# Products one slot earlier and norms turned in halves, in a four-layer network of attentions and feed-forward parts

## The chip, the cores and the metric

The kernel runs on one core of a Trainium2 chip. The metric is device time in microseconds (us) of one execution, less is better; a kernel is run several times and the median counts. An engine works through its own queue in the order in which the program was written, and engines wait for one another with counters (semaphores). TensorE (PE) multiplies matrices into PSUM banks, VectorE (DVE) and ScalarE (ACT) read and write PSUM and SBUF, GpSimd (POOL) works in SBUF only, SyncE (SP) issues the transfers.

## The reference

`x` is 2 x 256 tokens of 512 numbers, `ctx` 2 x 512 tokens. Eight steps follow on one another, each added to `x` and each fed with the layer norm of `x`:

```python
x = x + _L0_xattn_ref(_layernorm(x), ctx, ctx, mask, ...)      # 32 heads of 128, rotary, 8 key/value groups
x = x + _L0_ffn_ref(_layernorm(x), w12, b12, w3, b3)           # silu(x1) * x2, then w3
x = x + _L1_xattn_ref(_layernorm(x), ctx, ...)                 # keys: ctx and x; 16 heads of 96, 4 groups
x = x + _L1_ffn_ref(_layernorm(x), ...)                        # base product and 8 weighted experts of rank 16
x = x + _L2_xattn_ref(_layernorm(x), ctx, ...)                 # keys: ctx and x; 32 heads of 128, 4 groups
x = x + _L2_ffn_ref(_layernorm(x), ...)                        # best 16 of 64 experts of rank 16
x = x + _L3_xattn_ref(_layernorm(x), ctx, ctx, ...)            # 32 heads of 16
x = x + _L3_ffn_ref(_layernorm(x), ...)                        # 8-bit rows, 512 to 2048 to 512
```

An attention is, per head, `softmax(q k^T * scale) v`, and the heads together times the output weights. Everything is float32.

## The kernel before

**Precision.** Products of float32 are made of two planes: a high one (rounded to fp32r) and a low one (the rest). `passes` (line 337) issues three matmuls for one product: high x high, low x high, high x low (lines 339 to 341). What comes out of a product and goes into another is rounded on ScalarE and the rest taken by a subtraction on VectorE (`hi_act`, `lo_dve`). Weights are split on GpSimd (`split`, lines 377 and 379).

**Attention.** The class `Attention` serves the first three attentions. Four query heads make a group: the first attention has 8 groups, the second 4, the third 8. A *score tile* is 128 queries of one head against all keys of one batch, and a group has 16 of them (`TILES`). The keys are 512 in the first attention and 512 + 256 = 768 in the second and third, whose own tokens are keys too. A *unit* is the two tiles of one head and batch; a group has 8.

All engines walk through *slots* `k`, one for each score tile. What they do in slot `k`, in the order of their queues:

- TensorE: `scores(k)`, six passes (three of 512 and three of 256 columns) into a buffer of which there are two in the second and third attention (`depth`), so that they wait for the counter `s_pb` of tile k-2; then, in some slots, `attend(u)`, the products of probabilities and values of a unit (18 passes of 256 columns into `ps_o`); then `project`, the *parts* of the jobs that the tables give to the slot. A job makes the queries, keys, values or a piece of the output product of some group, and has 4 parts (3 for outputs in the second attention), each of three passes.
- VectorE: `largest(k)`, the row maximum (line 1282); then the *last pass* over tile k-1, which takes the low half of the scaled probabilities and counts up `s_pb` (line 1327); then the reciprocal of the row sum (lines 1335 and 1337), the jobs that ended, and the low part of a unit's result (line 1361).
- ScalarE: the scaled probabilities of tile k-1 (line 1225), jobs, the exponential of tile k (line 1252), the high part of a unit's result (line 1265).
- SyncE: the *crossing* of tile k-1, a transposing DMA (line 1072), which `attend` needs for both tiles of its unit; and the values' crossing (line 1080).

**The tables.** `ORDER`, `FIRST`, `MIDDLE` and `LAST` say in which slots of a group the parts run ("o1@8" is all parts in slot 8, "K1@2,2,3,3" two each in slots 2 and 3; capitals are keys and values of the own tokens, whose parts are half as wide). In the third attention's middle groups an even slot has four parts and an odd slot two; in its last group all parts stand in even slots, and likewise in the second's. `unit_at(k)` says which unit's products run in slot k: unit u in slot 2u + 5, an odd slot.

**Norms.** `Norm` number 1, 3 and 5 follow the first, second and third attention (`halves`). The first two row tiles of 128 tokens (half 0) are scaled while the attention ends; `dve_stats(1)` and, after GpSimd's power of -1/2, `dve_scale(1)` do the other two. TensorE turns each tile as it comes, column block `d` into bank `d`, so that each of the four banks is full only after the last tile; then `turn_act` and `turn_dve` make the two planes `xT`, bank by bank, and the next step's first product begins.

## Time and profile before

| | us |
|---|---|
| median of 3 runs | 1876.07 (1874.48 to 1881.0) |
| profiled execution | 1874.18 |
| its span | 1872.4 |
| TensorE busy | 1749.7 (93%) |
| TensorE weight loads | 1418.2 (76%) |
| VectorE busy | 1426.5 (76%) |
| ScalarE busy | 1048.8 (56%) |
| GpSimd busy | 886.8 (47%) |

The profile is of one execution, with times from the span's start. "PEclk" is the granted clock of TensorE as a share of 2.4 GHz. A row of the timeline has the start, the length, engine, line, operation, what is written and read, and, in brackets, the idle time before it and what ended it. Matmuls overlap, so the time that one takes is read from start to start, not from its length. On the page's chain of waits TensorE has 59% of the span, VectorE 19%.

### The profile page before, as it was taken

The numbers are of one execution on the slowest core, as the hardware profiler recorded it, in microseconds if no ns is written. First come the engines' busy times: TensorE is split into PE (matmuls) and PEld (weight loads), VectorE is DVE, ScalarE is ACT, GpSimd is POOL, SyncE is SP. The second block draws the span as 40 slices with busy tenths as digits, with TensorE's granted clock in tenths as the row PEclk, the third lists the DMA queues.
The fourth block names the chain that finished last, engine by engine and source line by source line (L and its number), as shares of the span: only waits on it lengthen the run. The fifth ranks groups of instructions, "written<-read, shape, count | busy, mean of one in ns | idle before, by whom it ended". The sixth has DMA issues, their size and how long they took to land.

```text
span 1872.4 us, 28955 instructions
## 1 busy us (share of the span) xinstructions
PE 1749.7 (93%) x9892; PEld 1418.2 (76%) x9892; DVE 1426.5 (76%) x3036; ACT 1048.8 (56%) x1999; POOL 886.8 (47%) x863
## 2 busy tenths in 40 slices
PE   6899999999888999979899999999989999998988
PEld 5677777787677788867788888888767778776755
DVE  6787888878777887756777778778864687777898
ACT  5766677667135565622656556556631487775333
POOL 6776776774732222053534444343347441333762
PEclk9999999999998999989999999999999999999999
DMA  5756756566418998851788878889762100120110
GB/s 183 147 105 147 139 116 143 133 114 124 116 39 162 203 202 166 154 124 47 141 172 175 157 164 187 160 172 186 148 144 88 46 19 6 51 87 29 68 46 23
DMA packets 524177, 226.13 MB, mean 121 GB/s; under 512 B 493696, under 2 KB 503168, under 8 KB 516736
## 3 DMA queue, kind: packets, MB, share of 16 engines
q1 hardware_dynamic: 524032, 224.28, 55.4%
q8 instruction: 81, 1.33, 0.3%
q14 instruction: 64, 0.52, 0.1%
HBM read 97.08 MB, written 5.24 MB: 55 GB/s over the span
## 4 chain that ended last, share of the span: by engine, by line
PE 59%; DVE 19%; issue 7%; ACT 5%; POOL 5%; DMA 4%; SPq 2%; POOLq 0%; DVEq 0%; ACTq 0%
PE ps_t L339 8%; PE ps_t L340 7%; PE ps_t L341 7%; PE ps_s L339 7%; PE ps_s L341 6%; PE ps_s L340 6%; PE ps_o L1900 3%; PE ps_o L339 3%; PE ps_o L340 3%; PE ps_o L341 3%; PE ps_t L1931 3%; ACT ps_s L1252 2%; PE ps_s L1886 2%; DVE l_q_lo L1002 2%; DVE nmax L1282 2%
## 5 line engine op out<-in xcount | busy, mean ns | idle before, releaser
L1252 ACT ACTIVATE ps_s<-ps_s,nmax 128x768 f32<-128x768 f32 (+1 forms) x320 | 252.4, 789 | 332.9 <-DVE nmax L1282 244.5
L1225 ACT ACTIVATE l_ab<-ps_s,rinv 128x768 f16<-128x768 f32 (+1 forms) x320 | 260.8, 815 | 73.3 <-DVE rinv L1337 59.2
L1327 DVE SCALAR_TENSOR_TENSOR l_ab<-ps_s,rinv,l_ab 128x768 f16<-128x768 f32 (+1 forms) x320 | 289.1, 903 | 1.1 <-ACT l_ab L1225 0.7
L1282 DVE TENSOR_REDUCE nmax<-ps_s 128x1 f32<-128x768 f32 x192 | 183.5, 956 | 126.6 <-PE ps_s L341 126.1
L339 PE MATMUL ps_o<-l_pt,l_v 128*128 128x256 f16 (+1 forms) x832 | 230.9, 278 | 15.1 <-DMA l_pt<-l_ab 5.5
L340 PE MATMUL ps_o<-l_pt,l_v 128*128 128x256 f16 (+1 forms) x832 | 229.5, 276 | 0.0
L341 PE MATMUL ps_o<-l_pt,l_v 128*128 128x256 f16 (+1 forms) x832 | 229.5, 276 | 0.0
L339 PE MATMUL ps_s<-l_k_hi,l_q_hi 128*128 128x512 f32 (+3 forms) x512 | 187.0, 365 | 24.1 <-DVE l_ab L1327 18.5
L377 POOL TENSOR_TENSOR wo_hi<-raw_big,one 128x512 fp32r<-128x512 f32 (+2 forms) x100 | 103.6, 1036 | 196.8 <-PE ps_t L341 120.3
L340 PE MATMUL ps_s<-l_k_lo,l_q_hi 128*128 128x512 f32 (+3 forms) x512 | 180.3, 352 | 0.0
L341 PE MATMUL ps_s<-l_k_hi,l_q_lo 128*128 128x512 f32 (+3 forms) x512 | 179.9, 351 | 0.0
L377 POOL TENSOR_TENSOR wq_hi<-raw_big,one 128x512 fp32r<-128x512 f32 (+1 forms) x100 | 101.4, 1014 | 136.2 <-DMA raw_big<-in_l_wq 64.2
L339 PEld LDWEIGHTS ps_s<-l_k_hi,l_q_hi 128*128 128x128 f32 (+1 forms) x512 | 96.7, 189 | 63.7 <-DVE l_ab L1327 32.2
L379 POOL TENSOR_TENSOR wq_lo<-raw_big,wq_hi 128x512 fp32r<-128x512 f32 (+1 forms) x100 | 129.5, 1295 | 7.8
L683 POOL TENSOR_TENSOR w_raw<-w_raw,w_row 128x512 f32<-128x512 f32 x32 | 41.0, 1282 | 192.6 <-DMA w_raw<-in_f_w 192.6
L2039 DVE TENSOR_TENSOR l_pt_lo<-ps_t,l_pt_hi 128x512 fp32r<-128x512 f32 x128 | 88.4, 691 | 49.6 <-ACT l_pt_hi L1973 47.0
L379 POOL TENSOR_TENSOR wo_lo<-raw_big,wo_hi 128x512 fp32r<-128x512 f32 (+2 forms) x100 | 120.6, 1206 | 7.8
L1279 DVE CUSTOM_DVE_ANT_0 ps_s<-ps_s,l_mask 128x512 f32<-128x512 f32 x128 | 88.7, 693 | 44.6 <-PE ps_s L341 44.4
L339 PE MATMUL ps_t<-xT_hi,wq_hi 128*128 128x512 f32 (+1 forms) x296 | 117.2, 396 | 3.9 <-DVE xT_lo L2156 2.7
L339 PEld LDWEIGHTS ps_o<-l_pt,l_v 128*128 128x128 f16 (+1 forms) x832 | 87.2, 105 | 43.8 <-issue 31.0
L340 PE MATMUL ps_t<-xT_lo,wq_hi 128*128 128x512 f32 (+1 forms) x296 | 111.0, 375 | 0.0
L341 PE MATMUL ps_t<-xT_hi,wq_lo 128*128 128x512 f32 (+1 forms) x296 | 110.6, 374 | 0.0
(386 smaller groups left out, 4953.0 us busy)
## 6 DMA issues: line engine op xcount, KB each, us to landing
raw_big<-in_l_wq SPq DMA_DIRECT2D x18, 1024.0 KB, 5.8
raw_big<-in_l_wo SPq DMA_DIRECT2D x18, 1024.0 KB, 6.0
w_raw<-in_f_w SPq DMA_DIRECT2D x32, 256.0 KB, 3.6
raw_big<-in_f_w SPq DMA_DIRECT2D x7, 1024.0 KB, 4.9
raw_kv<-in_l_wkv SPq DMA_DIRECT2D x12, 512.0 KB, 6.7
l_pt<-l_ab SPq DMA_TRANSPOSE x320, 3.7
raw_f<-in_f_w SPq DMA_DIRECT2D x4, 1024.0 KB, 4.8
w_nat<-in_f_w1n SPq DMA_DIRECT2D x16, 256.0 KB, 3.8
```

The source lines that it names most:

```text
L339: pe.matmul(o, a[0], b[0], start=start, stop=False)
L340: pe.matmul(o, a[0], b[1], start=False, stop=False)
L341: return pe.matmul(o, a[1], b[0], start=False, stop=stop)
L377: pool.tensor_tensor(hi, w, one[0:parts, 0:1].to_broadcast([parts, cols]), ALU.mult).then_inc(w_rdy[role], 1)
L379: pool.tensor_tensor(lo, w, hi.bitcast(F32), ALU.subtract).then_inc(w_rdy[role], 1)
L1225: e.activation(sp.ab[:, (k - 1) % 3, 0, :], self.scores_out(k - 1), ACT.Copy, scale=rinv[:, i:i + 1]).then_inc(s_pa, 1)
L1252: e.activation(self.scores_out(k), self.scores_out(k), ACT.Exp, bias=nmax[:, i:i + 1], scale=-1.0 if l.rope else 1.0, accum_out=rsum[:, i: ...
L1279: e.tensor_tensor_reduce(out=o, in0=o, in1=sp.mask[:, 2 * b + qt, :], scale=-1.0, scalar=F32_MAX, op0=ALU.add, op1=ALU.min, accum_out=nmax ...
L1282: e.tensor_reduce(nmax[:, i:i + 1], o, AX.X, ALU.max, negate=True).then_inc(s_max, 1)
L1327: e.scalar_tensor_tensor(out=b, in0=self.scores_out(t), scalar=rinv[:, i:i + 1], in1=a, op0=ALU.mult, op1=ALU.subtract).then_inc(s_pb, 1)
L1900: mm = e.matmul(ps_o[:, 0:SQ], l3v[blk % 2][:, k, g * P:(g + 1) * P], l3pt[u % 2][y][:, k, :], start=g == 0 and k == 0 and y == 0, stop=g ...
L2039: e.tensor_tensor(pt[1], ps_t[p % 2][:, :].rearrange("p (k q) -> p k q", q=P), pt[0].bitcast(F32), ALU.subtract).then_inc(s3["tlo"], 1)
```

## The change

Two things change, and no arithmetic with them.

- **Products.** In the second and third attention `unit_at` has a lag of four slots instead of five: unit u's products run in slot 2u + 4, an even slot, and with them ScalarE's and VectorE's reading of `ps_o`. The first attention keeps five. The tables stay.
- **Norms 1, 3 and 5.** A bank now holds two column blocks of one half (256 tokens) instead of one block of all 512. ScalarE and VectorE make the planes of half 0 as soon as its two tiles are turned; on VectorE that stands ahead of the scaling of half 1. The first product of the step behind is cut in two: what needs half 0 only is issued between the turning of tiles 1 and 2 (`f0_early`, `f1_early`, `f2_early`), the rest after the norm.

```diff
@@ Norm.dve
                     self.dve_stats(e, link, 1)
+                    if self.i == 7:
+                        self.dve_scale(e, 1)
+                        f3_norm_dve(e, link)
+                        return
+                    self.half_lo(e, 0)
                     self.dve_scale(e, 1)
-                    if self.i == 7:
-                        f3_norm_dve(e, link)
-                    else:
-                        turn_dve(e, self.c.g, self.c.hi, xT, self.banks)
+                    self.half_lo(e, 1)
                     return
@@ Norm
+            def pe(self, e, early=None):
+                if self.halves and self.i != 7:
+                    for t in range(TT):
+                        half = t // 2
+                        e.wait_ge(s_xn, TT * self.i + t + 1)
+                        for d in range(DK):
+                            mm = e.transpose(self.half_bank(half, d // 2)[:, d % 2, t % 2 * P:t % 2 * P + P],
+                                             xn[:, t, d * P:(d + 1) * P], ident[:, :])
+                            if t % 2 and d % 2:
+                                mm.then_inc(g_full, 1)
+                        if t == 1:
+                            early(e)
+                    return
@@ Norm.act
+                elif self.halves:
+                    for half in range(2):
+                        for p in range(2):
+                            hi_act(e, self.half_planes(half, p)[0], self.half_bank(half, p), self.c.g + 2 * half + p)
@@ Attention
             def unit_at(self, k):
 
-                return (k - 5) // 2 if k % 2 and 0 <= k - 5 < self.N else None
+                lag = 5 if self.l.rope else 4
+                return (k - lag) // 2 if k % 2 == lag % 2 and 0 <= k - lag < self.N else None
@@ the step after norm 1 (those after norms 3 and 5 likewise)
+        def f0_half(e, half):
+            o = ring_of(0, c0)
+            for d in range(DK):
+                half_turned(e, c0, half, d)
+                mm = passes(e, o[:, half * SQ:(half + 1) * SQ], planes(W["q"], slice(None), d, slice(0, P)),
+                            planes(xT, slice(None), d, slice(half * SQ, (half + 1) * SQ)), d == 0, d == DK - 1)
+            return mm
+
+        def f0_early(e):
+            e.wait_ge(w_rdy["q"], 8 * c0.q + 8)
+            take_bank(e, 0, c0)
+            f0_half(e, 0)
...
+            f0_half(e, 1).then_inc(g_full, 1)
```

TensorE's queue in the third attention's fifth group, slots 12 and 13, before. `ps_s<-l_k,l_q` are score passes, `ps_t<-xT,wq` parts of a query job, `ps_o<-l_pt,l_v` products of a unit; left out are the other passes of each run (6 score passes, 12 of four parts, 6 scores, 18 products, 6 of two parts).

```order
L339 MATMUL ps_s<-l_k_hi,l_q_hi 128x512
...
L339 MATMUL ps_t<-xT_hi,wq_hi 128x512
...
L339 MATMUL ps_s<-l_k_hi,l_q_hi 128x512
...
L339 MATMUL ps_o<-l_pt,l_v 128x256
...
L339 MATMUL ps_t<-xT_hi,wq_hi 128x512
...
```

The same two slots of the change (6 scores, 18 products, 12 of four parts, 6 scores, 6 of two parts):

```order
L339 MATMUL ps_s<-l_k_hi,l_q_hi 128x512
...
L339 MATMUL ps_o<-l_pt,l_v 128x256
...
L339 MATMUL ps_t<-xT_hi,wq_hi 128x512
...
L339 MATMUL ps_s<-l_k_hi,l_q_hi 128x512
...
L339 MATMUL ps_t<-xT_hi,wq_hi 128x512
...
```

The products moved from the slot with two parts to the slot with four.

The end of the third attention on TensorE, before: from the second last unit's products through two parts of the third output job, the last unit's, and the norm (`wo` are output parts; 18 products, 18 passes of six parts, 18 products, 6 of two parts).

```order
L339 MATMUL ps_o<-l_pt,l_v 128x256
...
L339 MATMUL ps_t<-wo_hi,l_q_hi 128x512
...
L339 MATMUL ps_o<-l_pt,l_v 128x256
...
L339 MATMUL ps_t<-wo_hi,l_q_hi 128x512
...
L478 MATMUL ps_s<-ident,xn 128x128 x3
```

The same place of the change, from the last unit's 18 products on (24 passes of eight parts; the norm's turning, 12 passes of the router's first half, the turning of the second half):

```order
L339 MATMUL ps_o<-l_pt,l_v 128x256
...
L339 MATMUL ps_t<-wo_hi,l_q_hi 128x512
...
L492 MATMUL ps_s<-ident,xn 128x128 x8
L339 MATMUL ps_t<-xT_hi,wkv_hi 64x256
...
L492 MATMUL ps_s<-ident,xn 128x128 x2
L492 MATMUL ps_t<-ident,xn 128x128 x2
```

The last products moved ahead of six parts, and a half of the next step's first product into the norm.

VectorE's queue at norm 1, before, and then of the change:

```order
L413 TENSOR_SCALAR veps<-mv 128x2
L418 TENSOR_SCALAR xn<-x,mv,rstd 128x512 x2
L528 TENSOR_TENSOR xT_lo<-ps_s,xT_hi 128x512 x3
L528 TENSOR_TENSOR xT_lo<-ps_t,xT_hi 128x512
```

```order
L413 TENSOR_SCALAR veps<-mv 128x2
L561 TENSOR_TENSOR xT_lo<-ps_s,xT_hi 128x2x256 x2
L418 TENSOR_SCALAR xn<-x,mv,rstd 128x512 x2
L561 TENSOR_TENSOR xT_lo<-ps_s,xT_hi 128x2x256
L561 TENSOR_TENSOR xT_lo<-ps_t,xT_hi 128x2x256
```

Half of the low planes moved ahead of the scaling of the second half.

## Rows read from the trace of the kernel before

**Rows 1.** Windows: first, middle, last groups of second, then third attention.
```profile
core 0: us, PE busy (x) PEld busy (x) DVE busy (x) ACT busy (x) POOL busy (x), PEclk, DMA share, GB/s
549.73:615.84 66.11, 57.61 (x337) 49.97 (x336) 47.71 (x95) 38.98 (x67) 18.68 (x24) 0.92 0.73 144
615.84:755.40 139.56, 133.61 (x817) 114.38 (x817) 114.65 (x226) 79.51 (x139) 38.75 (x48) 1.00 0.90 185
755.40:812.66 57.26, 54.88 (x336) 45.49 (x336) 45.11 (x90) 36.38 (x63) 11.07 (x15) 1.00 0.83 158
882.66:942.26 59.60, 53.89 (x317) 44.07 (x316) 43.65 (x88) 37.60 (x64) 25.19 (x25) 0.97 0.70 124
942.26:1327.71 385.45, 382.07 (x2323) 324.86 (x2322) 295.68 (x579) 231.04 (x396) 163.48 (x145) 1.00 0.84 170
1327.71:1382.18 54.47, 51.85 (x308) 40.57 (x307) 41.90 (x78) 33.00 (x56) 15.29 (x19) 1.00 0.83 158
```

**Rows 2.** Timeline, third attention, fifth group: an even and an odd slot.
```profile
1183.88 0.39 PE L339 MATMUL ps_s<-l_k_hi,l_q_hi 128*128 128x512 f32 x1
...
1184.91 0.40 PE L339 MATMUL ps_t<-xT_hi,wq_hi 128*128 128x512 f32 x1
...
1185.99 1.01 DVE L1327 SCALAR_TENSOR_TENSOR l_ab<-ps_s,rinv,l_ab 128x768 f16<-128x768 f32 x1
...
1187.66 0.39 PE L339 MATMUL ps_s<-l_k_hi,l_q_hi 128*128 128x512 f32 x1
...
1188.69 0.28 PE L339 MATMUL ps_o<-l_pt,l_v 128*128 128x256 f16 x1
...
1190.59 0.48 PE L339 MATMUL ps_t<-xT_hi,wq_hi 128*128 128x512 f32 x1
...
1192.05 0.39 PE L339 MATMUL ps_s<-l_k_hi,l_q_hi 128*128 128x512 f32 x1
```

**Rows 3.** Timeline, third attention, last group.
```profile
1354.99 0.50 PE L339 MATMUL ps_s<-l_k_hi,l_q_hi 128*128 128x512 f32 x1
...
1356.34 0.96 DVE L1282 TENSOR_REDUCE nmax<-ps_s 128x1 f32<-128x768 f32 x1
...
1357.21 1.01 DVE L1327 SCALAR_TENSOR_TENSOR l_ab<-ps_s,rinv,l_ab 128x768 f16<-128x768 f32 x1
...
1358.28 0.50 PE L339 MATMUL ps_s<-l_k_hi,l_q_hi 128*128 128x512 f32 x1 [0.58 <-DVE l_ab L1327]
...
1359.43 0.28 PE L339 MATMUL ps_o<-l_pt,l_v 128*128 128x256 f16 x1
...
1361.57 0.51 PE L339 MATMUL ps_s<-l_k_hi,l_q_hi 128*128 128x512 f32 x1
```

**Rows 4.** Waits of TensorE, whole span: us in total, times, longest.
```profile
PE ps_s L339 <- DVE l_ab L1327: 18.5, 26, 1.6
```

**Rows 5.** Timeline, third attention, first group, slots 4 and 5.
```profile
897.72 1.80 SPq L1080 DMA_TRANSPOSE l_v<-l_vab  x1
...
903.60 0.39 PE L339 MATMUL ps_o<-l_pt,l_v 128*128 128x256 f16 x1 [2.65 <-DMA l_v<-l_vab]
```

**Rows 6.** Timeline, end of the third attention.
```profile
1385.30 2.39 SPq L1072 DMA_TRANSPOSE l_pt<-l_ab  x1
...
1391.12 0.27 PE L339 MATMUL ps_o<-l_pt,l_v 128*128 128x256 f16 x1 [0.35 <-issue]
...
1394.33 0.50 PE L339 MATMUL ps_t<-wo_hi,l_q_hi 128*128 128x512 f32 x1 [1.08 <-DVE l_q_lo L1361]
```

**Rows 7.** Timeline, step behind norm 1: first pass, first reading of its bank.
```profile
490.21 0.76 PE L339 MATMUL ps_s<-xT_hi,wq_hi 128*128 128x512 f32 x1 [0.86 <-DVE xT_lo L528]
...
494.95 0.69 ACT L1476 ACTIVATE f_e<-ps_s,f_nb 128x512 f32<-128x512 f32 x1 [4.15 <-PE ps_s L341]
```

**Rows 8.** The crossings' tile, whole span: from issue to landing.
```profile
DMA to landing us min/median/max: 3.0/3.7/8.8
```

**Rows 9.** Windows: the first products of the third attention.
```profile
903.60:907.10 3.50, 3.50 (x19) 2.52 (x19) 0.07 (x1) 0.00 (x0) 2.21 (x2) 0.53 0.83 169
```

More of the change, by code:

```diff
@@ L471, in pool, with half_lo, half_planes, half_bank @@
                     e.wait_ge(s_xn, TT * (self.i + 1))
-            def pe(self, e):
+            def half_lo(self, e, half):
+                for p in range(2):
+                    lo_dve(e, *self.half_planes(half, p)[1::-1], self.half_bank(half, p), self.c.hi + 2 * half + p)
+            def half_planes(self, half, p):
+                return [a[:, 2 * p:2 * p + 2, half * SQ:(half + 1) * SQ] for a in xT]
+            def half_bank(self, half, p):
+                return self.banks[2 * half + p].rearrange("p (d t) -> p d t", d=2)
+            def pe(self, e, early=None):
[11 more added lines that the diff above has]
+                    return
                 if self.halves:
@@ L497, in act, with half_turned @@
                     f3_norm_act(e)
+                elif self.halves:
+                    for half in range(2):
+                        for p in range(2):
+                            hi_act(e, self.half_planes(half, p)[0], self.half_bank(half, p), self.c.g + 2 * half + p)
                 else:
                     turn_act(e, self.c.g, self.c.hi, xT, self.banks)
+        def half_turned(e, c, half, d):
+            e.wait_ge(g_free, c.g - 4 + 2 * half + d // 2 + 1)
         def split_context(e, b):
@@ L1384, in take_bank, with token_gemm @@
             return ring[r]
-        def token_gemm(e, n, c, a, b, kts, width=512):
+        def token_gemm(e, n, c, a, b, kts, width=512, begun=0):
             for t in range(TT):
-                o = take_bank(e, n + t, c)
+                o = ring_of(n, c) if t == 0 and begun else take_bank(e, n + t, c)
                 for k in kts:
-                    if c is c1:
-                        turned(e, c, k, n + t)
+                    if t == 0 and k < begun:
+                        continue
+                    if c is c1 and n == 0 and t % 2 == 0:
+                        half_turned(e, c, t // 2, k)
                     mm = passes(e, o[:, 0:width], a(k, t), b(k), k == kts[0], k == kts[-1])
@@ L1452, in f0_pe @@
                     n = 2 * j + (role == "o")
+                    if n == 0:
+                        continue
                     o = take_bank(e, n, c0)
                     for d in range(DK):
-                        turned(e, c0, d, n)
                         mm = passes(e, o, planes(W[role], slice(None), d, slice(j * P, (j + 1) * P)),
@@ L1522, in program, with f1_early @@
         s_f1h = sem("f1_experts_weighted")
+        def f1_early(e):
+            e.wait_ge(w_rdy["kv"], 8 * (c1.kv + 1))
+            o = take_bank(e, 0, c1)
+            for k in range(DK - 1):
+                half_turned(e, c1, 0, k)
+                passes(e, o[:, 0:256], xT_of(k, 0), planes(W["kv"], slice(None), k, slice(0, 256)), k == 0, False)
         def f1_pe(e):
-            e.wait_ge(w_rdy["kv"], 8 * (c1.kv + 1))
-            token_gemm(e, 0, c1, xT_of, lambda k: planes(W["kv"], slice(None), k, slice(0, 256)), range(DK), 256)
+            token_gemm(e, 0, c1, xT_of, lambda k: planes(W["kv"], slice(None), k, slice(0, 256)), range(DK), 256, begun=DK - 1)
             e.wait_ge(w_rdy["q"], 8 * (c1.q + 1))
@@ L1593, in f2_pool, with f2_half, f2_early @@
             split_all(e, "o", c2.o + 1, c2.g + 9)
-        def f2_pe(e):
-            e.wait_ge(w_rdy["kv"], 8 * (c2.kv + 1))
-            for d in range(DK):
-                turned(e, c2, d)
-                mm = passes(e, ps_t[0][0:64, :], planes(W["kv"], slice(None), d, slice(0, 64)),
-                            planes(xT, slice(None), d, slice(None)), d == 0, d == DK - 1)
-            mm.then_inc(s_f2r, 1)
+        def f2_half(e, half):
+            for d in range(DK):
+                half_turned(e, c2, half, d)
+                mm = passes(e, ps_t[0][0:64, half * SQ:(half + 1) * SQ], planes(W["kv"], slice(None), d, slice(0, 64)),
+                            planes(xT, slice(None), d, slice(half * SQ, (half + 1) * SQ)), d == 0, d == DK - 1)
+            return mm
+        def f2_early(e):
+            e.wait_ge(w_rdy["kv"], 8 * (c2.kv + 1))
+            f2_half(e, 0)
+        def f2_pe(e):
+            f2_half(e, 1).then_inc(s_f2r, 1)
             o = take_bank(e, 0, c2)
@@ L2482, in _ @@
             a0.pe(e, norms[0].pe)
-            norms[1].pe(e)
+            norms[1].pe(e, f0_early)
             f0_pe(e)
@@ L2487, in _ @@
             a1.pe(e)
-            norms[3].pe(e)
+            norms[3].pe(e, f1_early)
             f1_pe(e)
@@ L2492, in _ @@
             a2.pe(e)
-            norms[5].pe(e)
+            norms[5].pe(e, f2_early)
             f2_pe(e)
```

## The prediction

> **What bounds the kernel now.** I began with the windows by stage [rows 1]. In the six middle groups of the third attention (385 us, a fifth of the span) the matrix engine is busy for 382 us, VectorE for 296 us, and the DMA engines run at 0.84; the second attention's middle groups look alike. TensorE's queue sets the time there, and there is little idle time to win back: in the whole kernel the score passes wait 18.5 us for VectorE's last pass over a tile [rows 4]. A reader should see there that a gain can only come from the seams, and that an edit which makes TensorE wait inside a slot has nothing to hide behind.
>
> Then I took one pair of slots apart [rows 2]. A slot is one score tile. Six score passes take 1.03 us (1183.88 to 1184.91; I call this S), the four projection parts of the even slot 2.75 us (to 1187.66), so a part is 0.69 us. The odd slot has S, then the products of a unit (18 passes, 1188.69 to 1190.59, 1.90 us: A), then two parts with the change of bank, 1.46 us. Even 3.78, odd 4.39, the pair 8.17 us.
>
> The third view is the floor under a slot. The score passes of tile k wait until VectorE's last pass over tile k-2 is done, and in VectorE's queue that pass stands behind the maximum of tile k-1. So from the first score pass of k-1 to that of k there must pass: S, the maximum, the last pass. Rows 2 give its length without a wait: passes start at 1183.88, the last pass ends at 1185.99 + 1.01 = 1187.00, so 3.12 us and with the release 3.17. Rows 3 show it as the bound: in the last group the score passes start at 1354.99, 1358.28 and 1361.57, 3.29 us apart, whether two parts or a unit's products lie between, and the one at 1358.28 begins right at the end of VectorE's pass (1357.21 + 1.01). The 0.12 us more than 3.17 is the restart after a wait (S takes 1.15 us from 1358.28 to 1359.43). **Every slot costs the larger of its TensorE work and 3.17 us.**
>
> **The change, part by part: the products one slot earlier.** Nothing is added or removed; 18 passes move from each odd slot to the even one ahead. But the odd slots were balanced by them: the even slots carry four parts, the odd ones two in the middle groups and none in most of the first and last ones. Without A, an odd middle slot has 1.03 + 1.37 = 2.40 us of work under a floor of 3.17 us, and the even one 1.03 + 1.90 + 2.84 + 0.12 (restart) = 5.89. The new pair is 9.06 us against 8.17. The same with an odd slot that has no parts: 9.06 against 3.78 + 3.2 or so. With three parts in the even slot 8.37, with two 7.68.
>
> By groups, against the windows [rows 1]:
> - Third attention, middle: of a group's 8 pairs 6 become 9.06 and 2 (with narrower parts in the even slot) 8.38, 71.1 us; six groups 426.8 against 385.5: **+41.4**. The old window holds 6.8 us beyond its own regular pairs (four of 8.17, two of 7.50, two of 7.72 a group); half of that I let survive: +3.4.
> - Third, last group: six pairs of 8.37, two of 7.68, 65.6 against 54.5: **+11.1**.
> - Second, last group: three of 9.06, five of 8.37, 69.0 against 57.3: **+11.8**.
> - Second, middle: a group has two pairs with three parts in both slots, whose odd slot (3.09) nearly fills the floor; six of 9.06 and two of 8.37, two groups 142.2 against 139.6: **+2.6**. The old window has waits of its own there, which the longer even slots cover.
> - Third, first group: four pairs at the end go from about 7.1 to 9.06 (+7.8), one thin pair +0.3, and the values. Those are crossed by a DMA issued at 897.72, and the first unit's products wait for them until 903.60 [rows 5]. That time doesn't move, but the products now stand ahead of the fifth tile's passes instead of behind them. From 903.6: the products (3.5 us, since the granted clock is 0.53 there, the lower level of 1.2 GHz [rows 9]), two parts' worth of own keys, 1.4, then tile 5 and its floor, so tile 6 starts near 911.7 where the products ended at 907.1: +4.6. Together **+12.6**.
> - Second, first group: four pairs +0.9, the thin pair +0.4, the same values wait up to 4.6: **+8**.
>
> Sum inside the two attentions +87.5, with the surviving waits +90.9. Bounds: if the restart costs nothing (0.12 a pair over 92 pairs) and no values wait adds anything, +70; if the waits survive whole and the values cost 5 in each, +95.
>
> **The tails.** In the third attention the last tile's crossing is issued at 1385.30, and TensorE fills the time with six parts before the last products at 1391.12; after them only two parts remain, from 1394.33 [rows 6]. Now the products stand ahead of the six parts (they are queued behind a DMA wait) and nothing fills the wait of about 6 us. Afterwards come products, six and two parts, 1.9 + 5.5 us at the full clock, near 7 to 10 with some of it at half, so the end comes 3 to 6 us later; VectorE is late there anyway with its scaling of the norm, which takes 2 back. **+3.5** (0 to +6). In the second attention the last products come ahead of their parts in both kernels: 0.
>
> **The norm halves.** Three norms (after each of the first three attentions). Before, all four row tiles must be scaled and turned before the first rounding pass. Now the first half is rounded and its low part taken while TensorE and VectorE wait for the reciprocal root, and the first passes of the next product run then. The work is the same: two copies and two subtractions of 512 columns a half, 24 passes of 256 columns for 12 of 512. The row to read is the stretch from 490.21, the first pass, to 494.95, where ScalarE has its first full bank [rows 7]: 4.7 us at half and then full clock, of which the half of the passes goes ahead. Against it, the scaling of the second half waits some 0.7 us for the two early subtractions. Bounds a norm: 0 to 2 us; I take 1, nearer to the low end, as the second half's turning, rounding and subtracting remain in a row. **-3** (-6 to 0).
>
> Sum: 87.5 + 3.4 + 3.5 - 3 = +91. On the profiled execution (1874.2, span 1872.4) that is 1965; it lies 1.9 under the median, so 1967 against the median of 1876.1.
>
> **The rivals.**
> *The clock falls in the empty odd slots.* In the last groups and the third attention's first one some 22 odd slots have TensorE idle for 3.17 - 1.03 - 0.1, 2 us in each 8 to 9. The rows show that an idle stretch of 2.65 us [rows 5] was followed by 3.5 us with a granted clock of 0.53 [rows 9], where the same products took 3.5 instead of 1.9 us; waits of 0.6 us in the last group were followed by nothing. 2 us lies nearer to the first. Each fall costs about 1.6 us; if most of 22 slots pay it, +25 (up to +35): 1992.
>
> *The crossings come too late.* An odd tile's last pass to its unit's products was 0.66 + 4.39 + 3.78 + 1.03 = 9.9 us (the rest of its even slot, an odd one, an even one and S); now it is 5.89 - 3.12 + 3.17 + 1.15 = 7.1. Landing takes 3.7 us in the median, 8.8 at most [rows 8], and the sync queue sometimes is behind with other issues. If one in ten of the 96 units waits 1.5 us: +14, 1981. For it speaks DMA at 0.90 in the second attention; against it that half the landings are at 3.7.
>
> *Not slower: VectorE takes the last pass first.* In the long even slot VectorE and ScalarE run dry, so that tile k's probabilities are scaled well before tile k+1's scores. If the last pass of k were then done ahead of the maximum of k+1, the odd slot would cost its work of 2.40, the pair stay at 8.17, and the norms' 3 and some 6 of old waits in the second attention's middle groups would be won: 1867. It decides from a floor of 2.40 us or less. Against it: the edit leaves the order in which VectorE's instructions are written as it was, and in the last group the last pass of a tile runs right behind the next tile's maximum (1356.34, then 1357.21) [rows 3]. The Trainium skill ("TensorE: Matmul & The Clock Gate", the section on the array's architectural detail) says of these queues that "ACT/DVE are strict FIFO". By that rule the time could not come out at 1867; the trace agrees in the two rows named.
>
> *The lag is noise.* If the floor were covered by something I don't see and only the seams moved, 1876 within 3. The last group's even spacing of 3.29 speaks against it.
>
> **How the numbers follow.** The forecast as summed: 0.60. Clock: 0.20. Late crossings (alone or on top): 0.15. VectorE first: 0.02. Noise: 0.03. The predicted time is the likeliest one's, 1967. Range: the forecast's own bounds are +70 - 6 below and +95 + 6 above, 1940 to 1977; to leave out no more than two in ten I take in most of the clock's case: 1940 to 1994. About 0.3% (5.6 us) is what a measurement can tell from no change: faster 0.02, same 0.02, slower 0.96.
>
> **What would show it.** In the third attention's middle groups the score passes of even tiles wait about 0.8 us for VectorE's pass each, those of odd tiles nothing, first passes 5.9 and 3.2 us apart in turn; in the last group 5.2 and 3.2, with waits of 2 us. In all, TensorE's wait for that pass rises from 18.5 to about 100 us, and VectorE's, ScalarE's and TensorE's busy times stay. The first products of the third attention wait from about 898 plus the delay so far, for some 5 us. The rounding of the norm's first half runs ahead of the second half's scaling. I am wrong in the step on the floor if the odd slots take under 3 us, in the step on the clock if the granted clock falls inside the last groups, and in the sum if the middle groups' window is not 420 to 435 us long.

## The result, and the profile after

The changed kernel takes 2007.89 us (median of 4 runs, 2005.8 to 2009.4) against 1875.64 (median of 4 runs of the kernel before, one more than in the table ahead): ratio 1.0700, 95% interval 1.0680 to 1.0719. It is slower by 132 us, where +91 was forecast with a range that ended at 1994. The profiled execution has a span of 2006.2 us, 133.8 more than before.

The windows of the same stretches as in [rows 1], of the changed kernel (the last row of each attention ends at the first score pass of its last slot and is 15 slots long; before, these 15 slots took 53.98 and 51.19 us). Columns as in [rows 1]; the one before the last but one is the granted clock.

```profile
549.49:621.61 72.12, 57.04 (x337) 48.58 (x336) 48.16 (x96) 38.77 (x67) 20.12 (x26) 0.95 0.69 138
621.61:782.41 160.80, 143.46 (x816) 120.48 (x817) 114.63 (x225) 79.79 (x139) 37.63 (x47) 0.95 0.76 158
782.41:861.64 79.23, 65.03 (x327) 56.80 (x328) 44.45 (x87) 35.73 (x61) 9.23 (x12) 0.83 0.60 114
931.52:1010.17 78.65, 60.80 (x317) 48.60 (x316) 44.83 (x89) 38.42 (x66) 25.07 (x25) 0.87 0.50 94
1010.17:1443.07 432.90, 392.14 (x2321) 323.89 (x2321) 295.73 (x576) 230.04 (x394) 163.15 (x145) 1.00 0.74 151
1443.07:1513.86 70.79, 56.69 (x301) 45.30 (x301) 41.71 (x79) 32.84 (x55) 15.27 (x19) 0.88 0.63 123
```

Set against the terms of the prediction, from the same first score passes (its terms for the two last groups were for 16 slots; the sixteenth is in the last row here):

| stretch | before | after | more | forecast |
|---|---|---|---|---|
| second attention, first 16 slots | 66.11 | 72.12 | +6.0 | +8 |
| its middle 32 | 139.56 | 160.80 | +21.2 | +2.6 |
| its last 15 | 53.98 | 79.23 | +25.3 | +11.8 |
| third attention, first 16 slots | 59.60 | 78.65 | +19.1 | +12.6 |
| its middle 96 | 385.45 | 432.90 | +47.5 | +44.8 |
| its last 15 | 51.19 | 70.79 | +19.6 | +11.1 |
| all else (tails, norms) | 1116.5 | 1111.7 | -4.8 | +0.5 |

Two things are to be seen. The third attention's middle groups, the largest term, came out nearly as summed, at a granted clock of 1.00. And where the sum is far off, the granted clock is 0.83 to 0.95 where it was 1.00 or 0.97 before. (In the second attention's first group 0.95 is more than the 0.92 of before. That stretch also varies from run to run: with the lag alone, experiment 2, it took 77.2 us, so its +6.0 is good to some 5 us.)

The regular pair, TensorE and VectorE in the third attention's second group (answers to [rows 2]; start, length, then as there):

```profile
1016.01 0.39 PE L339 MATMUL ps_s<-l_k_hi,l_q_hi 128*128 128x512 f32 x1
1017.25 0.96 DVE L1316 TENSOR_REDUCE nmax<-ps_s 128x1 f32<-128x768 f32 x1 [2.78 <-PE ps_s L341]
1018.12 1.01 DVE L1361 SCALAR_TENSOR_TENSOR l_ab<-ps_s,rinv,l_ab 128x768 f16<-128x768 f32 x1
1019.27 0.47 PE L339 MATMUL ps_s<-l_k_hi,l_q_hi 128*128 128x512 f32 x1 [0.68 <-DVE l_ab L1361]
```

The odd slot takes 1019.27 - 1016.01 = 3.26 us, and its successor's score passes start 0.14 us after VectorE's last pass ends (1018.12 + 1.01). The even slot goes on to 1025.11, 5.84 us; the pair is 9.10, forecast 9.06. The waits of TensorE over the whole span (total, times, longest), beside [rows 4]:

```profile
PE ps_s L339 <- DVE l_ab L1361: 97.5, 92, 2.1
PE ps_o L339 <- DMA l_pt<-l_ab: 14.9, 2, 7.7
PE ps_o L339 <- issue: 13.2, 10, 2.6
PE ps_s L339 <- DVE l_k_lo L1034: 5.1, 3, 1.7
```

The first was forecast at about 100. The second is the two tails. The third and fourth were in no term: products wait for their crossing (the profile names "issue" there; which it was is shown below), seven of the ten times and 11.6 of the 13.2 us in slots of these two attentions, and the first score passes of three groups wait for the low plane of the own keys.

### The profile page after: what moved, and what is told of

It is laid out like the page before. It is cut to its first block, busy times and chain, and to the rows that moved or that the text cites. A ratio compares the mean times of both kernels' runs of the same rounds, so it can differ in the third digit from the quotient of the medians.

```text
span 2006.2 us, 28999 instructions
## 1 busy us (share of the span) xinstructions
PE 1788.8 (89%) x9916; PEld 1444.4 (72%) x9916; DVE 1431.0 (71%) x3036; ACT 1048.2 (52%) x1999; POOL 887.6 (44%) x863
## 3 DMA queue, kind: packets, MB, share of 16 engines
q1 hardware_dynamic: 524032, 224.28, 51.1%
## 4 chain that ended last, share of the span: by engine, by line
PE 66%; DVE 22%; issue 4%; ACT 4%; DMA 2%; POOL 1%; SPq 1%; DVEq 0%; POOLq 0%; ACTq 0%
PE ps_s L339 8%; PE ps_t L339 8%; PE ps_t L340 7%; PE ps_t L341 7%; PE ps_s L341 7%; PE ps_s L340 7%; DVE l_ab L1361 5%; PE ps_o L339 5%; DVE nmax L1316 4%; PE ps_o L340 4%; PE ps_o L341 4%; PE ps_o L1962 3%; PE ps_t L1993 3%; PE ps_s L1948 2%; DVE l_q_lo L1036 2%
## 5 line engine op out<-in xcount | busy, mean ns | idle before, releaser
L339 PE MATMUL ps_s<-l_k_hi,l_q_hi 128*128 128x512 f32 (+3 forms) x512 | 190.1, 371 | 106.8 <-DVE l_ab L1361 97.5
L339 PE MATMUL ps_o<-l_pt,l_v 128*128 128x256 f16 (+1 forms) x832 | 244.7, 294 | 36.0 <-DMA l_pt<-l_ab 14.9
L340 PE MATMUL ps_o<-l_pt,l_v 128*128 128x256 f16 (+1 forms) x832 | 242.8, 292 | 0.0
L341 PE MATMUL ps_o<-l_pt,l_v 128*128 128x256 f16 (+1 forms) x832 | 242.4, 291 | 0.0
L339 PEld LDWEIGHTS ps_o<-l_pt,l_v 128*128 128x128 f16 (+1 forms) x832 | 93.4, 112 | 67.9 <-issue 48.8
L1395 DVE SCALAR_TENSOR_TENSOR l_q_lo<-ps_o,v_out_scale,l_q_hi 128x256 fp32r<-128x256 f32 (+1 forms) x160 | 76.2, 476 | 64.7 <-ACT l_q_hi L1299 61.6
L1299 ACT ACTIVATE l_q_hi<-ps_o,v_out_scale 128x256 fp32r<-128x256 f32 (+1 forms) x160 | 74.8, 467 | 79.1 <-PE ps_o L341 79.1
```

What stands on the lines that cost most here:

```text
L339: pe.matmul(o, a[0], b[0], start=start, stop=False)
L340: pe.matmul(o, a[0], b[1], start=False, stop=False)
L341: return pe.matmul(o, a[1], b[0], start=False, stop=stop)
L1395: e.scalar_tensor_tensor(out=ot[1], in0=ps_o[0:hd, 0:SQ], scalar=vout[0:hd, kv % 2, b:b + 1], in1=ot[0].bitcast(F32), op0=ALU.mult, op1=AL ...
```

## The experiments

Each ratio is to the kernel before on the same chip (the kernel before took 1873.18, 1876.13 and 1875.73 us on the three chips used). Slot lengths are from first score pass to first score pass; slots are counted through both attentions, 0 to 63 and 64 to 191. The thin groups are the first and the last of each, where most odd slots have no parts; S and A are the score passes and a unit's products, as in the prediction.

**1. The norm's halves alone.**

```diff
-                lag = 5 if self.l.rope else 4
+                lag = 5
```

> The norm's halves alone; the products of the second and third attention stay five slots behind, as in the kernel before. My theory (the two parts of the change are independent, the halves win a little because the first half's passes and the rounding run while the reciprocal root is waited for): 1871 us, 3 to 5 under the kernel before, and the attentions' windows as long as in the kernel before, 385 us for the third one's middle groups. Rival (the halves win nothing, since TensorE's turning of the second half and VectorE's subtractions stay in a row): 1875 to 1876.

Measured: 1869.29 us, ratio 0.9973 (0.9956 to 0.9990), 4 to 5 us faster. Where: from the second attention's last slot to the third's first 69.9 us instead of 73.3; from the third's last slot to the next transposes of the feed-forward part 30.25 instead of 31.68; up to the second attention's first slot nothing (550.06, 549.73 before). The step behind norm 3, before and with the halves:

```profile
835.57 0.90 PE L478 MATMUL ps_s<-ident,xn 128*128 128x128 f32 x3 [3.11 <-DVE xn L418]
```

```profile
836.60 0.55 PE L339 MATMUL ps_s<-wkv_hi,xT_hi 128*128 128x256 f32 x1 [2.44 <-DVE xT_lo L561]
```

Before, TensorE waits for the second half to be scaled and can only then go on turning; with the halves what ends its long wait is the first half's low plane, and it starts on the product. So the three norms gave 0, 3.4 and 1.4 us where 1 each was forecast with bounds of 0 and 2: the sum is near, the second norm lies outside.

**2. The lag of four alone.** The same line of the change put into the kernel before.

```diff
-                return (k - 5) // 2 if k % 2 and 0 <= k - 5 < self.N else None
+                lag = 5 if self.l.rope else 4
+                return (k - lag) // 2 if k % 2 == lag % 2 and 0 <= k - lag < self.N else None
```

> The lag of four slots alone, with the norms whole as in the kernel before. My theory (all of the loss is the lag's): 2008 plus what the halves win, 2010 to 2013 us. Rival (the halves cost part of the 132 us, by moving the start of an attention or its banks): under 2005.

Measured: 2009.97 us, ratio 1.0722 (1.0692 to 1.0752). The whole loss is the lag's. The wait for VectorE's last pass is 97.5 us in 92 times, as in the changed kernel to the tenth. From the third attention's last slot to the next transposes it took 34.9 us instead of 31.7, the tail of +3.2 that the prediction had at +3.5; in the second attention's tail 73.1 against 73.3, nothing.

**3. The order of two passes on VectorE.** This is the test of the floor. In odd slots alone the last pass over the even tile goes ahead of the odd tile's maximum; not an instruction is added or taken away.

```diff
+                    first = not l.rope and k % 2
-                    if 0 <= k < self.N:
+                    if not first and 0 <= k < self.N:
                         largest(k)
...
                                                op0=ALU.mult, op1=ALU.subtract).then_inc(s_pb, 1)
+                    if first and 0 <= k < self.N:
+                        largest(k)
```

> The changed kernel with one order turned round on VectorE: in odd slots of the second and third attention the last pass over the even tile before stands ahead of the maximum of the odd tile (in even slots as before). The even tile's chain (maximum, exponential, reciprocal, scaling, last pass) takes some 5.5 us from its first score pass and its slot 5.0 to 5.9, so nothing is held up. Theory of the floor (the 3.17 us are score passes + maximum + last pass in this order): odd slots fall to their TensorE work, 2.4 us in the third attention's middle groups, pairs of 8.2 and that window 390 us instead of 433, last group under 52 instead of 71, no falls of the clock there; with the late crossings still in, 2008 - 107 + 10 = 1911 us (1895 to 1925). Rival (the 3.17 us have another cause, the passing of banks or ScalarE): 2000 or more.

Measured: 1900.28 us, ratio 1.0147 (1.0120 to 1.0175): 108 of the 132 us are gone, most falls of the clock behind the idle odd slots among them. The windows of the third attention's middle groups and last 15 slots, TensorE's waits for the last pass and at the products, and a pair of slots:

```profile
968.21:1357.36 389.15, 381.52 (x2320) 325.46 (x2321) 296.69 (x576) 227.90 (x395) 164.65 (x145) 1.00 0.81 169
1357.36:1412.67 55.31, 49.07 (x302) 40.26 (x300) 41.02 (x79) 32.70 (x57) 15.32 (x19) 1.00 0.71 151
```

```profile
PE ps_s L339 <- DVE l_ab L1362: 18.1, 23, 1.6
PE ps_o L339 <- issue: 22.9, 16, 3.8
```

```profile
1218.21 1.02 DVE L1362 SCALAR_TENSOR_TENSOR l_ab<-ps_s,rinv,l_ab 128x768 f16<-128x768 f32 x1
1218.59 0.39 PE L339 MATMUL ps_s<-l_k_hi,l_q_hi 128*128 128x512 f32 x1
1219.82 0.96 DVE L1316 TENSOR_REDUCE nmax<-ps_s 128x1 f32<-128x768 f32 x1 [0.59 <-PE ps_s L341]
1221.01 0.39 PE L339 MATMUL ps_s<-l_k_hi,l_q_hi 128*128 128x512 f32 x1
```

The last pass over the even tile starts at 1218.21, before the odd tile has a score; the odd slot is 2.42 us, its TensorE work, and the next score passes wait for nothing. The window fell from 433 to 389 us as expected. The last group took 55 us, not under 52: there four even slots wait 0.8 to 1.2 us for the odd tile's last pass, whose maximum now stands behind the even tile's pass, and a pair is 6.7 to 7.5 us and not 6.1 ([rows 3] has two slots of 3.29). The floor of 3.17 us is therefore no property of VectorE's work but of the order maximum, last pass. Of VectorE's queue the Trainium skill says ("TensorE: Matmul & The Clock Gate", the section on the array's architectural detail) that "ACT/DVE are strict FIFO"; the two runs agree with it, since the written order alone moved 44 us in this window.

**4. The parts moved to where TensorE is idle.** The other way round the floor: two parts in the even slots, four in the odd ones, and the thin groups' parts into the odd slots.

```diff
-                    even = 4
+                    even = 4 if l.rope else 2
...
-            "l2": "o0@0,0,0,2 o1@2,2,4,4 o2@4,6,6,6 o3@8,8,10,10 o0@12,12,12,14 o1@14,14,16,16",
+            "l2": "o0@1,1,1,3 o1@3,3,5,5 o2@5,7,7,7 o3@9,9,11,11 o0@13,13,13,15 o1@15,15,17,17",
```

(and in the same way in the first groups' and the second attention's tables)

> The changed kernel with the same projection parts placed otherwise: in the second and third attention the even slots, which now have the products, get two parts and the odd slots four (before: four and two), and in the thin groups the parts stand in the odd slots. Theory of the floor (a slot costs the larger of its TensorE work and 3.17 us; the lag as such costs nothing): even middle slots 1.03 + 1.90 + 1.37 = 4.3, odd 1.03 + 2.75 = 3.8, pairs of 8.1 to 8.2 us as in the kernel before, no falls of the clock; 1872 us (1862 to 1885). Rival (the shorter way from an odd tile's last pass to its unit's products is what costs: it is now 8.17 - 3.12 + 1.03 = 6.1 us, less still than the 7.0 of the changed kernel): TensorE waits for crossings in one unit of five for 1.5 us, 1900 us or more.

Measured: 1902.64 us, ratio 1.0156 (1.0132 to 1.0179). Between the two theories. The floor did what was said of it: pairs of 4.39 + 3.78 = 8.17, the last 15 slots of the third attention in 51.1 us at a clock of 1.00. But the rival was right about the rest:

```profile
PE ps_s L339 <- DVE l_ab L1361: 16.2, 17, 2.4
PE ps_o L339 <- issue: 28.9, 15, 4.3
```

The 28.9 us lay at a few fixed slots: 16, 22, 32, 38, 54, 96 and 128, mostly 2 to 3 us each, in slots of 8 to 10 us that would take 3.3 to 5.1; 1.4 to 1.8 us are lost behind each wait besides. All but 22, 38 and 54 are a group's first slots. That pointed to the sync queue. In the changed kernel it looks thus ahead of slot 16: VectorE's last pass over tile 13, the sync queue, and TensorE's first product of slot 16:

```profile
613.80 1.01 DVE L1361 SCALAR_TENSOR_TENSOR l_ab<-ps_s,rinv,l_ab 128x768 f16<-128x768 f32 x1
```

```profile
611.38 1.42 SPq L1106 DMA_TRANSPOSE l_pt<-l_ab  x1
...
613.79 0.64 SPq L358 DMA_DIRECT2D raw_big<-in_l_wq  x1
...
617.84 0.63 SPq L351 DMA_DIRECT2D raw_kv<-in_l_wkv  x1
618.56 2.57 SPq L1106 DMA_TRANSPOSE l_pt<-l_ab  x1
```

```profile
624.80 0.42 PE L339 MATMUL ps_o<-l_pt,l_v 128*96 128x256 f16 x1 [1.90 <-issue]
```

Seven loads of the next group's weights go out from 613.79 to 618.47. The odd tile is ready at 614.81, its crossing is only issued behind them, 3.75 us later, and lands 6.15 us after that, where 3.7 is the median [rows 8]. Slots 22, 32 and 38 look alike: their crossings are held 2.4 to 3.9 us behind loads or moves and land in 5.2 to 7.0. Slots 96, 128 and 160 do not. There the crossing stands behind two or three loads but goes out at once, and it is the landing that is long, 7.7, 8.0 and 6.9 us. Ahead of slot 96:

```profile
1075.29 1.01 DVE L1361 SCALAR_TENSOR_TENSOR l_ab<-ps_s,rinv,l_ab 128x768 f16<-128x768 f32 x1
```

```profile
1075.42 0.43 SPq L351 DMA_DIRECT2D raw_big<-in_l_wq  x1
1075.89 0.43 SPq L351 DMA_DIRECT2D raw_kv<-in_l_wkv  x1
1076.42 3.30 SPq L1106 DMA_TRANSPOSE l_pt<-l_ab  x1
```

```profile
1084.22 0.27 PE L339 MATMUL ps_o<-l_pt,l_v 128*128 128x256 f16 x1 [1.39 <-issue]
```

The tile is ready at 1076.30 and its crossing is issued 0.12 us later. In the kernel before the same crossings were as late (tile 13's was held 3.44 us and landed in 6.30); its products stand a slot further back and did not wait so long for them.

**5. The bulk loads one slot later.** They stood in odd slots, ahead of an odd tile's crossing, which did little harm with products one slot later. The next two kernels have them in even slots, behind it: the first with the changed kernel's tables, the second with the parts in odd slots.

```diff
-                if s == 13 and g % 2 and g + 2 < l.groups:
+                if s == 14 and g % 2 and g + 2 < l.groups:
...
+                if g and s == 0:
+                    self.move_queries(e, g, range(3))
...
-                if s == (3 if g else 6):
+                if s == (4 if g else 6):
...
-                if s == 13 and g + 2 < l.groups:
+                if s == 14 and g + 2 < l.groups:
                     next_weights(g + 2)
-                if s == 15 and g + 1 < l.groups:
-                    self.move_queries(e, g + 1, range(3))
```

> The changed kernel with the sync queue's bulk loads (next weights, the packed output weights, the packed queries' moves) one slot later, from odd slots into even ones, where they stand behind an odd tile's crossing and no longer ahead of it. Theory (the second attention's middle groups lost 19 us more than summed because crossings were issued behind six to eight other DMAs, and each wait was followed by a fall of the clock): the waits at slots 16, 22, 32, 38, 96, 128 and 160 go, 2008 - 19 = 1989 us; the second attention's middle groups take 145, not 161. Rival (the crossings land late by themselves): 2005 to 2008 and the same waits.

Measured: 1990.89 us, ratio 1.0622 (1.0595 to 1.0649), 17 us less than the changed kernel (15 by the ratios). Slots 16, 22, 32 and 38 went from 10.8, 7.4, 9.9 and 9.6 to 5.9, 5.2, 5.9 and 5.2, and the waits in 96, 128 and 160 went too: their crossings now land in 3.7 to 3.9 us. So the bulk loads are the cause in all seven slots, and in five of them by the landing: in 96, 128 and 160 nothing was held, and in 22 and 38 the crossing is now even held longer (3.8 and 4.0 us) and only lands sooner (in 4.1 and 4.0 us). In slots 16 and 32 both fell, and which of them counts is open. The second attention's middle groups took 153.6 us, not the 145 expected: shorter waits came up in slots 20, 24, 34, 36 and 40, behind the packed output weights' loads and the moves in their new places, so that only part of this stretch's loss is mended.

```profile
624.15:777.79 153.64, 138.23 (x816) 116.10 (x817) 114.94 (x225) 80.14 (x139) 38.70 (x48) 0.99 0.82 166
```

> Both moves: parts in the odd slots and the sync queue's bulk loads in even slots. In the run with the parts moved alone TensorE waited for crossings at slots 16, 22, 32, 38, 54, 96 and 128 only, 2 to 3 us each with 2 us more after it, 34 us in all. Theory (these waits are the sync queue's bulk loads ahead of a crossing): 1902.6 - 34 = 1868 us, the lag of four slots then costs nothing. Rival (the shorter way of a crossing costs by itself): 1895 to 1903.

Measured: 1879.07 us, ratio 1.0025 (1.0011 to 1.0039). Of the 132 us 3 are left (5 by the ratio). But the norm's halves are in this kernel too: against the kernel of experiment 1, which has them alone, it is still 7 us slower by the differences of the medians and 10 by the ratios. The third attention's middle groups are faster than in any kernel so far, 381.9 us with TensorE busy for 381.0:

```profile
955.53:1337.45 381.92, 380.99 (x2322) 326.66 (x2320) 296.38 (x575) 228.99 (x395) 162.62 (x145) 1.00 0.83 172
```

The expected 1868 was missed by 11: the first groups are 4 and 7 us longer than before, with the values' wait in slots 4 and 68 (11.4 us for slot 68) in them, and the second attention's middle is 6 longer, with waits for crossings in slots 20, 24, 34 and 38. Nothing of this is the lag in the regular slots.

**6. The granted clock.** In the last groups, even slots of one S, A and three parts took 6.8 us in the changed kernel and 5.15 where the clock held. One such slot: the wait ahead, and the clock in the 3.4 us behind it.

```profile
1459.93 0.47 PE L339 MATMUL ps_s<-l_k_hi,l_q_hi 128*128 128x512 f32 x1 [2.07 <-DVE l_ab L1361]
```

```profile
1460.31:1463.71 3.40, 3.40 (x16) 2.57 (x15) 2.69 (x4) 1.69 (x2) 0.00 (x0) 0.50 0.84 181
```

In this stretch TensorE is at 1.2 GHz and does what takes 1.7 us at 2.4 GHz. 16 even slots of the thin groups are 1.6 us longer so, one of them (slot 50) 3.1: 27 us in all. Of 21 even slots behind an idle time of 2 us these 16 had a fall; 6, 8, 70, 178 and 186 had none. Such slots are to be told from a wait for something else by filling the idle time. Both kernels below add work, six passes of 512 columns in each empty odd slot, whose sums nobody reads; shown is the second of them, where `o` is the bank.

```diff
+                    if not l.rope and 5 <= k < self.N and k % 2 and not self.parts.get(k):
+                        ...
+                        for _ in range(2):
+                            passes(e, o, planes(xT, slice(None), 0, slice(0, P)), planes(xT, slice(None), 0, slice(0, 512)), True, True)
```

> The changed kernel, and in each of the 24 odd slots without parts in the first and last groups of the second and third attention TensorE does six more passes of 512 columns (1.4 us) into a bank that is free, whose sums nobody reads. TensorE then idles some 0.7 us in such a slot, not 2. Clock theory (the idle 2 us bring the granted clock down, and the next slot's passes take twice as long for some 3 us): some 16 falls of 1.65 us go away, 2008 - 26 = 1982 us (1978 to 1990), although TensorE does 33 us more work; the even slots of the last group of the third attention take 5.2 us, not 6.8. Rival (the long even slots come from a bank or a transfer that they wait for): 2008 or more, even slots still 6.8.

Measured: 1999.71 us, ratio 1.0673 (1.0647 to 1.0700), 8 us less than the changed kernel. Most even slots of the last groups were 5.1 to 5.2 us as the clock theory said, but the sum came out far from 1982: in slots 51, 179 and 181 the filling passes had to wait 3 us for the bank that they went to, and behind two of these waits the clock fell all the same (slots 52 and 182, 7.3 and 6.4 us). As a price this run is inconclusive; the next has another bank, and the bulk loads in even slots.

> The bulk loads in even slots (as in loads_even, 1990.9 us) and the filling passes of filled_slots in the 24 odd slots without parts, now into a bank that nobody reads late: in filled_slots TensorE waited in slots 51, 179 and 181 for 3 us each before the filling passes, 8 us of artefact, so that its verdict on the price of the clock's falls was blurred. Clock theory: all 16 or so falls in the first and last groups go, 1.65 us each, 1991 - 27 = 1964 us (1958 to 1970), which is also what the sum of the prediction comes to when late crossings and falls are taken out of the measured time (1967). Rival (falls cost half as much as read from the slots): 1977 or more.

Measured: 1970.40 us, ratio 1.0494 (1.0477 to 1.0511), 20.5 us less than the kernel with the bulk loads alone by the medians, 24 by the ratios, 25.6 by the spans, although TensorE does some 33 us more work. 23.8 us of it lie in the three stretches that had the falls (79.2 to 68.3, 78.6 to 72.3 and 69.3 to 62.7 us). The third attention's last 15 slots, without and with the filling passes (both with the bulk loads moved):

```profile
1434.37:1503.63 69.26, 55.16 (x301) 44.00 (x301) 41.70 (x79) 32.89 (x55) 15.28 (x19) 0.90 0.61 123
```

```profile
1412.62:1475.35 62.73, 58.30 (x342) 47.52 (x343) 41.71 (x79) 33.12 (x55) 15.32 (x19) 1.00 0.69 135
```

41 more passes were recorded, some 9 us of work at the full clock, and the stretch is 6.5 us shorter, at a clock of 1.00 instead of 0.90. The falls were the clock's own and not a wait. Expected were 27 us; 20 to 26 is what the run can say.

**7. Both mended, in two ways.** The order of experiment 3 with the loads of experiment 5:

> Last pass of the even tile first in odd slots, and the sync queue's bulk loads in even slots: both causes mended with the tables of parts as they are. Theory: 1911 - 34 = 1877 us, less where the last groups' pairs fall under the 6.6 us of the kernel before (6.1): 1866 to 1878, so about the kernel before or a little under it. Rival (something else of the lag remains): 1890 or more.

Measured: 1892.68 us, ratio 1.0104 (1.0084 to 1.0124), the rival's side of the line. Slots 16, 22, 32 and 38 are at 5.8, 5.1, 7.5 and 5.6 us; the last groups are 10 and 4 us longer than before, with waits of 0.8 to 1.5 us for the odd tile's last pass, and slot 68 is 12.4 us: the odd slots being short, the values are asked for still earlier, and TensorE waits for them 6.1 us. So this order helps balanced groups and not thin ones.

The last kernel takes from each what was shown to win: the halves; a lag of four for units 4 to 55 of the third attention alone, with two and four parts; elsewhere a lag of five.

```diff
-                    even = 4
+                    even = 4 if l.rope else 2
...
-                lag = 5 if self.l.rope else 4
-                return (k - lag) // 2 if k % 2 == lag % 2 and 0 <= k - lag < self.N else None
+                lo, hi = (4, self.N // 2 - UNITS) if self.l is L2 else (0, 0)
+                for u in range(max(k // 2 - 3, 0), min(k // 2, self.N // 2)):
+                    if k == 2 * u + (4 if lo <= u < hi else 5):
+                        return u
+                return None
...
-                if s == 13 and g % 2 and g + 2 < l.groups:
+                if s == 14 and g % 2 and g + 2 < l.groups:
```

Some parts of the third attention's first and last groups move by a slot besides, so that the seams between the lags are balanced.

> A mending built from the readings: the norm's halves; the second attention with a lag of five; in the third attention the units 4 to 55 have a lag of four with two parts in even and four in odd slots, the first and last groups' products stay five slots behind (so the values' wait, the filled wait at the end and the balance of the last group stay as before), and the next weights' loads stand in even slots. Theory: the middle groups of the third attention take 382 us (so many in parts_and_loads) and not 387 (in halves_alone), all else as in halves_alone: 1869.3 - 5 = 1864 us, about 0.6% under the kernel before. Rival (the 5 us are given back at the seams between the lags): 1869 or more.

Measured: 1864.67 us, ratio 0.9943 (0.9930 to 0.9957): faster than the kernel before and the changed one. The middle groups of the third attention, with the halves alone and here:

```profile
942.19:1329.38 387.19, 382.40 (x2324) 324.72 (x2322) 297.54 (x579) 230.64 (x396) 163.02 (x145) 1.00 0.84 169
```

```profile
940.62:1323.62 383.00, 381.40 (x2321) 326.58 (x2320) 296.41 (x575) 228.83 (x395) 162.69 (x145) 1.00 0.82 171
```

In this window 4.2 us are gained over the halves alone, and TensorE's idle time falls from 4.8 to 1.6 us. For the whole kernel the gain over the halves alone is 0.3% by the ratios, and the two intervals just touch; the stretches at the seams take 2.2 us more. What is clear is that this kernel is faster than the one before.

## Why the prediction was right in sign and too small

Two steps of the sum failed: it put the clock's falls behind the empty odd slots at nothing, where the runs showed 20 to 27 us, and it put late crossings at nothing, where they cost 19.8 us in seven slots. Both were seen and priced, but as rivals beside the sum. In the spans: 91 forecast, 27.2 for the falls, 19.8 for the crossings, 3.3 for the keys' low plane, less 3.4 for old waits that did not survive and 5.3 by which the tails, the norms and all else stayed under their forecast, make 132.6 of the 133.8 us.

**The floor: right.** 9.10 a pair against 9.06, 432.9 us for a window forecast at 420 to 435, 97.5 us of waits against 100. It is shown by two runs that take it away in different ways, the order on VectorE (433 to 389 us) and the parts (433 to 392), and not only by the match. One part of the match is luck: the sum let half of the window's old waits survive (+3.4), and none did (slot 83, one of them, went from 5.44 to 3.26 us); 4.1 us of late crossings in slots 96, 128 and 160 stood in their place.

**The clock: the rival was true, and it stood beside the sum where it belonged in it.** The prediction gave it +25 and a chance of 0.20; the slots give 27 and the filled slots 20 to 26. The text had set the idle 2 us nearer to the 2.65 us of [rows 5], which was followed by the fall of [rows 9], than to the waits of 0.6 us, which were followed by none. From that reading the fall was the likelier case. It explains what is beyond the forecast in the third attention's first group (+6.5: slots 72, 74, 76 and 78), its last (+8.5) and the second attention's last (+13.5).

**The crossings: the rival was true, but not spread.** The prediction spread landing times of 3.7 to 8.8 us over 96 units and gave +14 with a chance of 0.15. The long landings are there, but the loss sits in seven fixed slots, where the crossing stands behind bulk loads: by experiment 5 it is the long landing (6.7 to 8.0 us) in five of them, and in slots 16 and 32 that or the 3.8 us for which the sync queue held the crossing. The window in which it shows most is the second attention's middle, +2.6 against +21.2 (slots 16, 22, 32 and 38 are 15.7 us longer than their like, by late crossings and what the clock loses behind them; slots 31 and 47 2.2 us, by the keys), and behind it stands an omission: the lag's change turned the parity of the products round, and the sync queue's table of loads had a parity too, which the prediction didn't go through slot by slot, although it named the sync queue as late at times.

**The keys' low plane: missed.** With a slot of 3.3 us instead of 4.4 ahead of slots 16, 32 and 48, the keys of the next group come 1.7 us too late for the first score passes: slots 15, 31 and 47 take 4.3 us where 3.19 is the floor, +3.3 in all. The floor was taken as the only bound on a short slot.

**Alternatives that were addends.** Forecast 1967, with the clock 1992, with the crossings 1981: all three together, 91 + 25 + 14 = 130, or 2006 us; measured were 132 and 2007.9. That this is so close is partly chance: the crossings' 14 came from another count than the 19.8 measured, and the keys and the old waits cancel. The two rivals exclude neither each other nor the forecast, yet each was given a chance as if it took the forecast's place, and the range ended where one of them alone would. Taken from the other side, the kernel of experiment 6 with most of both removed takes 1970.4 us, 3 from the 1967 of the sum, though with the keys' wait and some late crossings still in it.

**The rest.** The values' wait in the third attention's first group was as told (slot 68 11.0 us, 4.3 of it for the values). The tails: +3.2 against +3.5 and 0 against 0. The norms: -3.9 by the medians (-5.1 by the ratio) against -3. The second attention's first group +6.0 against +8, no closer than it varies. The rival by which VectorE would take the last pass first did not happen by itself, and its arithmetic (an odd slot of 2.40 us) was right to 0.02 when the order was made so.

Open: of the 21 even slots behind an idle 2 us five had no fall, 178 and 186 (5.15 and 4.53 us) next to others that had one. No run here tells why. Nor does one tell what of the late crossings at slots 16 and 32 is late issue and what slow landing. And experiment 5 did not clear the second attention's middle fully; another distribution of its loads wasn't tried.

## What to carry to other kernels

When work is moved by one slot in a pipeline with a period of two, draw up the pair for every engine and every queue: what stood opposite it (projection parts), what stood in the same parity (bulk loads, key planes), and which order on another engine sets the shortest slot. Rivals that can be true together belong into one sum, and the range must reach to all of them at once. A step that leaves TensorE idle again and again can cost more than its idle time: here 16 of 21 empty slots also slowed the work behind them.

## What the runs showed of the hardware

Idle stretches of 2.0 to 2.1 us, once in 7 to 12 us, were in 16 of 21 cases followed by a stretch at a granted clock of 0.50 (3.4 us in the row shown); idle stretches of 0.7 to 1.4 us, one in each pair of 8.4 to 9.1 us in the third attention's middle groups, were followed by none. Six passes of 512 columns in the long ones, work that nobody needs, made the kernel 20 to 26 us faster. A crossing behind two to eight loads or moves landed in 5.2 to 8.0 us in the seven slots named, against 3.7 in the median; with the loads moved behind it, those of slots 16, 32, 96, 128 and 160 landed in 3.6 to 3.9.
